# Rows of feed-forward tile 0 normalised in slot 32, eleven of its column blocks in slots 33 to 36

## What was changed

Three things move, and the layout of the buffers with them. (1) In slot 32 each engine waits until the projections and the attention of slot 31 are over (attn_done), and the four row blocks of feed-forward tile 0 are loaded, normalised, transposed and put into H2[0] between the pieces of the slot. All twelve loads of w1 and w2 are issued at the start of slot 32, no longer two blocks per slot. (2) Column blocks 0 to 10 of tile 0 run inside slots 33 to 36 (three, three, three, two), in one pair of PSUM banks (1 and 2). (3) join_A then stands ahead of block 11. In later tiles the row work sits one block later (transposes after blocks 14, 16, 18, 20 instead of 13, 15, 17, 19). UB, H2[0], HN, SL and the row buffer X2L are laid over buffers that are dead after slot 31; the x rows of blocks 28 and 29 go to buffers of their own (XE).

```diff
+NEARLY = 11
-    W3 = sbt("W3", [128, FC, D], BF16)
-    UB = sbt("UB", [128, FC, TW], BF16)
-    H2 = [sbt("H2%d" % i, [128, NKC, TW], BF16) for i in range(2)]
+    UB = sbt("UB", [128, FC, TW], BF16)
+    H20 = sbt("H20", [128, NKC, TW], BF16)
+    HN = [sbt("HN%d" % i, [128, D], BF16) for i in range(2)]
+    SL = [sbt("SL%d" % i, [128, TW], BF16) for i in range(2)]
+    X2L = [sbt("X2L%d" % i, [128, D], BF16) for i in range(2)]
+    W3 = sbt("W3", [128, FC, D], BF16)
+    H2 = [H20, sbt("H21", [128, NKC, TW], BF16)]
...
+    def early(s):
+        return {NS + 1: (0, 1, 2), NS + 2: (3, 4, 5), NS + 3: (6, 7, 8), NS + 4: (9, 10, None)}.get(s, (None,) * 3)
+    def w12bank(t, mc):
+        return (1, 2) if t == 0 else (2 * (mc % 2), 2 * (mc % 2) + 1)
+    def attn_done(e):
+        e.wait_ge(S["p_v"], 2 * NS)
+        e.wait_ge(S["p_o"], 2 * (NS - LAG_G))
+        e.wait_ge(S["s_v"], 2 * NS)
+        e.wait_ge(S["g_q"], 2 * NS)
+        e.wait_ge(S["g_k"], 2 * NS)
...
# tensor_A, in each slot (three places; the fourth transpose at the slot's end)
+            if s == NS:
+                h2transpose(e, 0)
+            if ka is not None:
+                w12(e, 0, ka)
...
+    def w12(e, t, mc):
+        k = t * FC + mc
+        rows = min(128, DFF - mc * 128)
+        lag = 0 if t == 0 else 1
+        b1, b2 = w12bank(t, mc)
+        if t == 0:
+            e.wait_ge(S["d_w12_%d" % (mc // 4)], 32)
+        if mc == 0:
+            e.wait_ge(S["v_h2"], 4 * t + 4)
+        if k == 0:
+            e.wait_ge(S["s_lk"], 2 * NS)
+        if k > lag:
+            e.wait_ge(S["s_silu"], k - lag)
...
+        if k > lag:
+            e.wait_ge(S["v_u"], k - lag)
...
# tensor_B (vector_B and scalar_B alike)
-        join_A(e)
...
+                if t == 0 and mc < NEARLY:
+                    continue
+                if t == 0 and mc == NEARLY:
+                    join_A(e)
+                w12(e, t, mc)
...
-                if t + 1 < NT and mc in (13, 15, 17, 19):
-                    h2tr(4 * (t + 1) + (mc - 13) // 2)
+                if t + 1 < NT and mc in (14, 16, 18, 20):
+                    h2transpose(e, 4 * (t + 1) + (mc - 14) // 2)
             if t == 0:
+                e.wait_ge(S["v_pad"], 1)
                 e.wait_ge(S["d_w3_0"], 16)
                 e.wait_ge(S["d_w3_1"], 32)
...
# vector_A, in each slot
+            if s == NS:
+                hnorm(e, 0)
+                h2evict(e, 0)
+            if ka is not None:
+                umul(e, 0, ka)
             if wo:
                 x2half(0)
+            if s == NS:
+                hnorm(e, 1)
...
# gpsimd_A
-            if s >= NS:
-                if s == NS:
-                    e.wait_ge(S["p_v"], 2 * NS)
-                    e.wait_ge(S["v_dk"], 2 * NS)
-                for b in range(2 * (s - NS), min(6, 2 * (s - NS) + 2)):
+            if s == NS:
+                attn_done(e)
+                for b in range(6):
                     c0, c1 = FBLK[b]
                     e.dma_start(out=W1[:, :, c0:c1], in_=w1v[:, :, c0:c1]).then_inc(S["d_w12_%d" % b], 16)
                     e.dma_start(out=W2[:, :, c0:c1], in_=w2v[:, :, c0:c1]).then_inc(S["d_w12_%d" % b], 16)
+                for n in range(4):
+                    hinv(e, n)
...
# sync_prog (x2load is as before, with a wait for the stores of x2d ahead of the first two)
         for w in range(NS):
+            if w == NS - LAG_W:
+                attn_done(e)
+                for n in range(4):
+                    x2load(n)
             e.wait_ge(S["v_x2"], 2 * w + 2)
             e.dma_start(out=x2d[w * 128:(w + 1) * 128, :], in_=X2[w % 2]).then_inc(S["d_s2%d" % (w % 2)], 16)
```

More of the change, by code:

```diff
@@ L98, in build_nc @@
     BF = [sbt("BF%d" % i, [128, TW], F32) for i in range(2)]
[L99 to L108, removed]
+    QT0 = sbt("QT0", [128, NHP, TW], BF16)
+    KT0 = sbt("KT0", [128, NHP, TW], BF16)
+    VT0 = sbt("VT0", [128, 4, D], BF16)
     LQ = sbt("LQ", [128, TW], F32)
@@ L116, in build_nc @@
     EK = sbt("EK", [128, TW], BF16)
+    XN = [sbt("XN%d" % i, [128, D], BF16) for i in range(2)]
+    QT = [QT0, sbt("QT1", [128, NHP, TW], BF16)]
+    KT = [KT0, sbt("KT1", [128, NHP, TW], BF16)]
+    VT = [VT0, sbt("VT1", [128, 4, D], BF16)]
+    XE = [sbt("XE%d" % i, [128, D], BF16) for i in range(2)]
+    WO = sbt("WO", [128, NKC, D], BF16)
+    XP = [sbt("XP%d" % i, [128, D], BF16) for i in range(2)]
+    XW = [PTMf[:, i * D:(i + 1) * D] for i in range(2)]
+    KX = [sbt("KX%d" % i, [128, 512], BF16) for i in range(2)]
+    AM = [[sbt("AM%d%d" % (g, h), [128, 4, 128], BF16) for h in range(2)] for g in range(2)]
+    OT = [sbt("OT%d" % i, [128, NHP, 128], BF16) for i in range(2)]
     X2 = [PREG[:, i * D:(i + 1) * D] for i in range(2)]
@@ L131, in build_nc @@
     W2 = sbt("W2", [128, NKC, DFF], BF16)
+    UB = sbt("UB", [128, FC, TW], BF16)
[3 more added lines that the diff above has]
+    X2L = [sbt("X2L%d" % i, [128, D], BF16) for i in range(2)]
     W3 = sbt("W3", [128, FC, D], BF16)
-    UB = sbt("UB", [128, FC, TW], BF16)
-    H2 = [sbt("H2%d" % i, [128, NKC, TW], BF16) for i in range(2)]
+    H2 = [H20, sbt("H21", [128, NKC, TW], BF16)]
     Y1 = [sbt("Y1%d" % i, [128, D], BF16) for i in range(2)]
     ZB = sbt("ZB", [128, D], F32)
-    X2L = [sbt("X2L%d" % i, [128, D], BF16) for i in range(2)]
     XSL = [sbt("XSL%d" % i, [128, D], BF16) for i in range(2)]
-    HN = [sbt("HN%d" % i, [128, D], BF16) for i in range(2)]
-    SL = [sbt("SL%d" % i, [128, TW], BF16) for i in range(2)]
     LG = ZB[0:NES, 0:512].rearrange("p (g n) -> p g n", n=GRP)
@@ L194, in xwbuf @@
     def xwbuf(n):
-        return XN[n % 2][:, :] if n in (NS - 4, NS - 3) else XP[n % 2][:, :] if n in (NS - 2, NS - 1) else XW[n % 2]
+        return XE[n % 2][:, :] if n in (NS - 4, NS - 3) else XP[n % 2][:, :] if n in (NS - 2, NS - 1) else XW[n % 2]
     def xwsem(n):
@@ L363, in ssk @@
                 e.matmul(PSS[:, :], CN["bdm"][:, :], SK[:, :], start=True, stop=True).then_inc(S["p_ssk"], 1)
+            ka, kb, kc_ = early(s)
             if gl:
@@ L396, in tensor_A @@
                 ktr(1)
+            if s == NS:
+                h2transpose(e, 1)
+            if kb is not None:
+                w12(e, 0, kb)
             if pj:
@@ L410, in tensor_A @@
                 upd(1, 1)
+            if s == NS:
+                h2transpose(e, 2)
+            if kc_ is not None:
+                w12(e, 0, kc_)
             if pj:
@@ L433, in tensor_A, with h2transpose @@
                 vproj(P1, 1)
+            if s == NS:
+                h2transpose(e, 3)
+    def h2transpose(e, n):
+        bank = PKB[1 if n < 4 else 6]
+        if n == 0:
+            attn_done(e)
+        e.wait_ge(S["v_hn"], n + 1)
+        y = 4 * (n // 4 - 1)
+        if n > 0:
+            e.wait_ge(S["v_h2"], n)
+        if y > 0:
+            e.wait_ge(S["v_y1t"], y)
+        for kc in range(NKC):
+            i = e.transpose(bank[:, kc * 128:(kc + 1) * 128], HN[n % 2][:, kc * 128:(kc + 1) * 128],
+                            CN["ident"][:, :])
+        i.then_inc(S["p_h2"], 1)
+    def w12(e, t, mc):
[11 more added lines that the diff above has]
+            e.wait_ge(S["s_silu"], k - lag)
+        for kc in range(NKC):
+            i = e.matmul(PK[b1][0:rows, :], W1[:, kc, mc * 128:mc * 128 + rows],
+                         H2[t % 2][:, kc, :], start=(kc == 0), stop=(kc == NKC - 1))
+        i.then_inc(S["p_w1"], 1)
+        if k > lag:
+            e.wait_ge(S["v_u"], k - lag)
+        for kc in range(NKC):
+            i = e.matmul(PK[b2][0:rows, :], W2[:, kc, mc * 128:mc * 128 + rows],
+                         H2[t % 2][:, kc, :], start=(kc == 0), stop=(kc == NKC - 1))
+        i.then_inc(S["p_w2"], 1)
     def tensor_B(e):
         PZ, PTB, PM, PMB = PK[4:6], PKB[6], PK[7], PKB[7]
-        join_A(e)
[L439 to L449, removed]
         def y1tr(n, h2done):
@@ L475, in permtr @@
             i.then_inc(S["p_pt"], 1)
-        for n in range(4):
-            h2tr(n)
-        e.wait_ge(S["v_pad"], 1)
         for t in range(NT):
-            e.wait_ge(S["v_h2"], 4 * t + 4)
             for mc in range(FC):
[L483 to L498, removed]
+                if t == 0 and mc < NEARLY:
[3 more added lines that the diff above has]
+                w12(e, t, mc)
                 if t > 0 and mc == 2:
@@ L796, in vector_A @@
                     state0(1)
+            if s == NS:
+                h2evict(e, 1)
+            if kb is not None:
+                umul(e, 0, kb)
             if pj:
@@ L807, in vector_A, with hnorm, h2evict, umul @@
                 hevict(s + 4)
+            if s == NS:
+                hnorm(e, 2)
+                h2evict(e, 2)
+            if kc_ is not None:
+                umul(e, 0, kc_)
             if wo:
                 x2half(1)
+            if s == NS:
+                hnorm(e, 3)
+                h2evict(e, 3)
             if pj:
                 dqk(2 * s + 1)
+    def hnorm(e, n):
+        if n == 0:
```

(106 more changed lines are left out.)

## The computation

```python
# x: (16, 2048, 1024); 16 heads of 64; DFF = 2736
h = rmsnorm(x, g_attn)
x2 = x + gla(h)                      # gated linear attention, a scan over time, then Wo
h = rmsnorm(x2, g_ffn)
a = x2 + (silu(h @ w1) * (h @ w2)) @ w3
y1 = layernorm(x + a)
out = layernorm(y1 + routed_ffn(y1))  # groups of 16 tokens, 64 slots, f1, relu, f2
```

## Where the time went without the edit

| What | us |
|---|---|
| time, median of 3 runs | 2234.42 |
| the profiled execution's own time | 2244.41 |
| its span on the slowest core (core 4) | 2242.9 |
| spans of the eight cores | 2223.9 to 2242.9 |
| TensorE (PE) busy | 2040.2 (91%) |
| VectorE (DVE) busy | 1129.8 (50%) |
| ScalarE (ACT) busy | 841.2 (38%) |
| GpSimd (POOL) busy | 549.6 (25%) |

### Its profile

How to read it: one execution, slowest core, us unless ns; L and a number is a source line. 1 busy time by engine, 2 the same in 40 slices (tenths; PEclk the granted TensorE clock), 3 DMA queues, 4 the chain that set the end, 5 groups by cost and what they waited for, 6 DMA issues and landing times.

```text
span 2242.9 us, 45864 instructions; the slowest of 8 cores (2223.9 to 2242.9 us)
## 1 busy us (share of the span) xinstructions
PE 2040.2 (91%) x15712; PEld 991.6 (44%) x15712; DVE 1129.8 (50%) x2019; ACT 841.2 (38%) x1522; POOL 549.6 (25%) x740
## 2 busy tenths in 40 slices
PE   1899999999999972999999999999999996787997
PEld 0344444444444431444444444444444445772332
DVE  1466778777777762233333333333333234554666
ACT  1665666666666520201111110202020103555665
POOL 3233343343434341000000000000000012334554
PEclk9888999999999995999999999999999997988999
DMA  8911112221221389871706243010100054315555
GB/s 100 131 25 39 39 44 53 44 53 40 51 46 34 58 112 164 129 95 33 98 32 76 58 61 72 12 47 11 48 11 29 11 193 139 116 47 93 110 119 128
DMA packets 107103, 156.94 MB, mean 70 GB/s; under 512 B 17232, under 2 KB 58832, under 8 KB 105856
## 3 DMA queue, kind: packets, MB, share of 16 engines
q0 software_dynamic: 51344, 68.33, 22.7%
q1 hardware_dynamic: 55536, 85.68, 13.7%
HBM read 172.49 MB, written 59.24 MB: 103 GB/s over the span
## 4 chain that ended last, share of the span: by engine, by line
PE 79%; DMA 6%; issue 5%; DVE 5%; ACT 3%; SPq 1%; POOL 1%; DVEq 0%; ACTq 0%; POOLq 0%
PE PK L490 14%; PE PK L496 14%; PE PK L520 14%; PE PK L263 13%; PE PK L271 5%; PE PK L281 4%; PE PK L561 3%; PE PK L614 2%; DMA F<-pmd 2%; PE PK L547 2%; DMA fbias<-fb 1%; PE PK L595 1%; PE PK L321 1%; DVE BF L705 1%; DMA X2L<-x2d 1%
## 5 line engine op out<-in xcount | busy, mean ns | idle before, releaser
L1134 ACT ACTIVATE SL<-PK 128x512 bf16<-128x512 f32 (+1 forms) x176 | 105.1, 597 | 756.5 <-PE PK L490 756.5
L869 DVE TENSOR_TENSOR UB<-SL,PK 128x512 bf16<-128x512 bf16 (+1 forms) x176 | 120.9, 687 | 435.8 <-PE PK L496 435.8
L490 PE MATMUL PK<-H,W 128*128 128x512 bf16 (+1 forms) x1408 | 334.6, 381 | 1.6 <-DVE H L828 1.6
L496 PE MATMUL PK<-H,W 128*128 128x512 bf16 (+1 forms) x1408 | 333.7, 380 | 0.0
L520 PE MATMUL PK<-W,UB 128*128 128x512 bf16 x1408 | 306.6, 379 | 0.0
L496 PEld LDWEIGHTS PK<-H,W 128*128 128x128 bf16 (+1 forms) x1408 | 138.4, 98 | 166.9 <-issue 2.0
L520 PEld LDWEIGHTS PK<-W,UB 128*128 128x128 bf16 x1408 | 136.8, 98 | 165.7 <-issue 3.3
L490 PEld LDWEIGHTS PK<-H,W 128*128 128x128 bf16 (+1 forms) x1408 | 134.5, 98 | 158.3 <-issue 9.8
L1247 POOL TENSOR_TENSOR QT<-QR,EQ 128x512 bf16<-128x512 bf16 x64 | 74.4, 1163 | 443.1 <-ACT EQ L1064 443.1
L281 PE MATMUL PK<-WO,OT 128*128 128x512 bf16 x512 | 129.7, 399 | 2.2 <-DVE permreg L774 1.3
L263 PE MATMUL PK<-HT,WQ 128*128 128x512 bf16 x512 | 126.2, 391 | 2.7 <-ACT KR L1034 2.7
(11 more groups left out here) (146 smaller groups left out, 3086.7 us busy)
## 6 DMA issues: line engine op xcount, KB each, us to landing
W<-w POOLq DMA_DIRECT2D x10, 1024.0 KB, 47.9
y<-OU SPq DMA_DIRECT2D x18, 512.0 KB, 10.0
x2d<-permreg SPq DMA_DIRECT2D x32, 256.0 KB, 2.0
xsd<-permreg SPq DMA_DIRECT2D x32, 256.0 KB, 2.1
X2L<-x2d SPq DMA_DIRECT2D x32, 256.0 KB, 3.4
XSL<-xsd SPq DMA_DIRECT2D x32, 256.0 KB, 2.9
f1d<-f POOLq DMA_DIRECT2D x4, 2048.0 KB, 24.3
f2d<-f POOLq DMA_DIRECT2D x4, 2048.0 KB, 41.7
```

Of the source, the lines that this page charges most:

```text
L490: i = e.matmul(PK[2 * (mc % 2)][0:rows, :], W1[:, kc, mc * 128:mc * 128 + rows], H2[t % 2][:, kc, :], start=(kc == 0), stop=(kc == NKC - 1))
L496: i = e.matmul(PK[2 * (mc % 2) + 1][0:rows, :], W2[:, kc, mc * 128:mc * 128 + rows], H2[t % 2][:, kc, :], start=(kc == 0), stop=(kc == NKC ...
L869: e.tensor_tensor(UB[0:rows, mc, :], SL[k % 2][0:rows, :], PK[2 * (mc % 2) + 1][0:rows, :], ALU.mult).then_inc(S["v_u"], 1)
L1134: e.activation(SL[k % 2][0:rows, :], PK[2 * (mc % 2)][0:rows, :], AF.Silu).then_inc(S["s_silu"], 1)
```

## A guess before measuring

The prediction took w3, which may only load after the join, as the bound: its product starts near 947 instead of 975.8, 28 us saved, the rest unchanged, so 2234 - 28 = 2206 us, range 2186 to 2226.

## On the chip

The kernel now needs 1.0% less time.

The kernel takes 2222.59 us (median of 20 runs) where the kernel before takes 2238.9 us (median of 20). The ratio is 0.9899, with a 95% interval of 0.9863 to 0.9936: 1.0% faster, 23 us of 2238.9, by the interval 14 to 31. The profiled execution's own time is 2223.92 us, its span 2222.4 us on core 7, and the eight cores span 2175.8 to 2222.4 us.

A forecast was written before the change was run, and what follows sets the result against it.

The forecast's parts named there:

- three steps: Attention's end to the w3 product: gap of some 43 us goes, slots 32 to 36 lengthen, w3 lands near 947.
- the first two steps of the mechanism: Between attention and feed-forward: gap of some 43 us goes; slot 32 ends 21 us later, slots 33 to 36 take 67.
- the third: At the w3 product: w3 loads only after the join, 45 us with row traffic, landing near 947 instead of 975.8.
- the sum: Times from slot 32's end (827) over slot 36 (894), join (901) and blocks (941) to w3 landing (947).
- Slot 32 was said to grow by 21 us: Slot 32: twelve weight-load issues, then two row-load rounds of 8 to 10 us; ends at 827 instead of 806.
- Slots 33 to 36 were said to take 21 us more: Slots 33 to 36: with 38 us of blocks, some 17 filling idle time, 67 us instead of 46, to 894.
- The way to no gain that the prediction named: Slots 32 to 36: queued weight loads delay rows and blocks, another 30 us stall; w3 near 975, time 2236.
- The join was said to cost 7 us: Behind slot 36: the join without the weight traffic costs 7 us, ending at 901.
- The last eleven blocks with their transposes: Behind the join: eleven more blocks 38 us and four transposes 2, to 941, ahead of w3 near 947.
- w3 was said to land 45 us behind the join's end: Behind the join: w3's 5.8 MB take 38 us at 150 GB/s, 45 with row traffic, landing near 947.

## Looking back

### Why the prediction was right

The prediction said 2206 us, 28 less than before, by three steps: a 43 us gap goes, slots 32 to 36 pay for it, and the load of w3, which may start only behind the join (where all engines wait for the end of attention), has the last word. The kernel became 1.0% faster, 23 us with an interval of 14 to 31, and the first two steps of the mechanism are as forecast; in the third, w3 shares the last word with TensorE's own order. The main cause: TensorE's gap of 44.7 us between attention and feed-forward (a store and two serial rounds of row loads, each 8 to 11 us beside the weight loads) shrinks to 6.6 us, and eleven column blocks run in slots that had TensorE idle for a quarter of the time. From the last value product of attention to the first w3 product the cores now take 155.4 us (mean of the six whose clock was full there) instead of 180.7. With the rows moved and no early block this stretch was 169.6 us, so the rows are worth 11 us and the blocks on top of them 14; issuing all weight loads at once in the kernel before, which the change does as well, was worth nothing (180.5 us, ratio 1.0011).

Point by point, in the terms of the sum, with times counted from that last value product and means of six to eight cores:

- Slot 32 was said to grow by 21 us; it grew by 23.6 (15.2 to 38.8). Of this some 16 us are the first stall: TensorE runs its program in order, and the transposes of row 0 stand ahead of work that was ready. Row 0 waited for its load and its sum of squares and then, 0.2 to 3.2 us longer, for GpSimd, which issued twelve weight loads (0.87 us each) before its two small steps on the row: the stall was 15.95 to 15.98 us on every core, and 12.6 to 15.3 us with eight loads to issue. The forecast had the issues and the row loads one behind the other; the first row load ran beside the issues. Putting the small steps ahead of the loads was not tried.
- Slots 33 to 36 were said to take 21 us more for 38 us of blocks, 17 of them in idle time; they took 25.8 more (40.8 to 66.6), so 12 us of the blocks were free. This is the most mis-sized term: the forecast took the slots' length (46 us) from the slowest core of the profile, of which these slots took 44.8 us by the measure used here, and the eight cores had 40.8 on the mean, so there was less idle time to fill. The way to no gain that the prediction named, blocks that stall for their weights, did not come about: TensorE was busy 64.3 of 68 us in these slots (core 5).
- The join was said to cost 7 us; it cost 6.6. The last eleven blocks with their transposes were said to take 40, and then 6 of waiting for w3; they took 43.5 in all, and the wait was 0 to 2.3 us.
- w3 was said to land 45 us behind the join's end and to start its product at 947, which is at 154 us; it landed at 155, 43 us after its issue. This near hit is in part luck: the join ended 4 us later than forecast, and a load some 2 us shorter made up for part of it. TensorE, said to be through with its blocks at 148 us and to wait from there on, was through at about 154.6 (155.4 less a mean wait of 0.8), which did not show because in the sum the landing of w3 alone counted.
- Of the 25 us of the stretch about 2 are lost behind it, which the forecast did not have: the eight tiles from the first to the last w3 product take 878.3 us instead of 876.6, and on every core the chain of waits has a row load of x + x2 there (14.57 us on core 5, where the median of these loads is 3.2 us); that it meets the staging of the routed part's weights, which begins while w3 still loads and runs on behind it, is argued and was not tried.

That the change gives 25 us and not more has two reasons, which lie within some 2 us of one another. One is TensorE's order: the stall in slot 32, then the slots, the join and eleven blocks come to 155. The other is the weights: w3 may be issued only behind the join, and takes 43 us then, beside other loads. When the row work was put at the end of slot 32, the slot became 7 us shorter and the stretch only 2: the join's last store now fell into the weight traffic, and the gap grew from 6.6 to 10.8 us. With a quarter of the w1 and w2 loads left out as well, the gap fell to 6.1 and the stretch to 149.0. Before the change, w3 was issued 43 us earlier and landed at the same moment (154 us), amid the rest of w1 and w2, 27 us before TensorE came for it: this slack is what the change has used up. With a quarter of w1 and w2 left out as well as with all of them, w3 took 43 us from its issue, so the end of the join set when it landed.

The row loads run on SyncE's queue and the weights on GpSimd's, and yet a row load of 256 KB took 7.7 us beside the weights (median of eight, core 5), against 3.4 us over the whole kernel before (median of 32, core 4). The Trainium skill's page "DMA: Bandwidth & Descriptors" says under "Rules for kernel authors" that spreading transfers over issuing engines does not help bandwidth, since they all run on the same 16 DMA engines. The trace agrees: where these row loads ran, the share of these engines was 1.09 (779 to 808 us, core 5) and 1.06 (884 to 926).

The median of 2222.59 us is 16.6 us above 2206. The kernel before, too, took 4.5 us more in these runs than the 2234.42 that the forecast started from, and the steps above account for some 4 (28 forecast, 25 less 2 measured). The remaining 8 us are less than what TensorE's granted clock, which no step of the forecast had, does from run to run: the four of the 20 executions in which every core's mean granted clock was 0.974 or more took 2194 to 2200 us, and the sixteen in which at least two cores were under 0.97 took 2213 us and more. That the median still lay 3 us within the upper bound of the range, 2226, is to that extent luck.

### What to carry to other kernels

A gap between two stages is paid for with the slots into which its work goes: count what an in-order engine stands still for there (here the gap lost 38 us and slot 32 grew by 23.6, 20.6 of them two stalls), and look at every engine's order in it: here a small step on GpSimd stood behind twelve load issues, and their end set the end of a 16 us stall of TensorE, up to 3 us later than the data was there. Putting the dependent pieces behind the slot's ready work made slot 32 7 us shorter. Then look for the next thing that cannot move: here the load of w3 could not start before the join and took 43 us, as long as the eleven blocks that were left behind it (43.5), so that more early blocks would only have waited for w3 (an estimate from these two numbers, not tried), and a shorter slot 32 was mostly given back. While the DMA engines were full, an earlier issue did not land sooner (w1 and w2 at 121 us instead of 122, w3 at 154 and 155 us, issued at 69 and at 112); fewer bytes did (w1 and w2 at 86 instead of 109).

### What the runs showed of the hardware

The granted clock of TensorE fell to 0.81, between its two levels of 0.50 (1.2 GHz) and 1.00 (2.4 GHz), on pairs of cores and at different times, for some 160 us at once, while TensorE was 95% busy and more. Another core with 94% in the same stretch kept 1.00. Busy time by stretch after, first core 0, then core 7 (the clock stands third from the end):

```profile
100.00:200.00 100.00, 95.34 (x601) 43.33 (x610) 63.21 (x128) 61.82 (x117) 28.12 (x32) 0.81 0.20 31
...
900.00:1000.00 100.00, 91.39 (x439) 42.46 (x449) 32.51 (x50) 12.61 (x22) 12.93 (x22) 0.97 0.92 148
```

```profile
100.00:200.00 100.00, 93.93 (x732) 45.41 (x730) 71.07 (x147) 69.66 (x133) 33.99 (x37) 1.00 0.22 36
...
900.00:1000.00 100.00, 100.00 (x424) 43.49 (x422) 30.70 (x46) 9.23 (x16) 6.52 (x14) 0.81 0.76 115
```

Cores 0 and 1 had it between 60 and 250 us and came to the last value product at 792 us instead of 771 to 773; cores 6 and 7 had it from about 890 us on, with a chain of eight matmuls at 2.10 us instead of 1.73, and took 901 instead of 878 us from the first to the last w3 product; cores 2 to 5 had neither and span 2175.8 to 2188.9 us. In the profile of the kernel before, all eight cores had the first (0.82 to 0.83 between 60 and 250 us). In another profile of the same attention program (the kernel before with its loads at once) only cores 0 and 1 did. So about 20 us of a core's span hang on it, as much as on the change, and the slowest core of a run decides; what sets it off was not tried. The page "TensorE: Matmul & The Clock Gate" of the Trainium skill names, in Part 1, a peak-current limiter at 13/16 of the clock for a whole die; the level fits the rows, the whole die does not: of the four cores of one die, two had 0.81 here and two 1.00.
